# A gate product on rows that are not yet normalised

## The edit

The gate's weights are centred over the 256 features, once and early, by GpSimd. TensorE turns the rows of `acc`, not those of `x2n`, and multiplies them by the centred weights; VectorE multiplies the product by `rstd`, the row's inverse standard deviation, which gives the same logits since a row's mean drops out against centred weights. The statistics are made for all tiles and one square root and one reciprocal serve all five. ScalarE makes `x2n` from `acc` with scale `rstd` and bias `shift = -mean * rstd`, after the exponential. The filler products between the turned tiles are changed in number and PSUM bank.

```diff
--- before.py
+++ after.py
@@ -25,6 +25,7 @@
 ACT = mybir.ActivationFunctionType
 AX = mybir.AxisListType
 RMAX = bass.bass_isa.ReduceOp.max
+RADD = bass.bass_isa.ReduceOp.add
 
 N = 625
 H, D = 8, 32
@@ -254,6 +255,9 @@
         prob = sb("prob", [R, NT, NX])
         red = sb("red", [R, NT])
         logit = sb("logit", [R, NT, NX])
+        gate_sums = sb("gate_sums", [128, KC, NX])
+        gate_c = sb("gate_c", [128, KC, NX])
+        shift = sb("shift", [R, NT])
         den = sb("den", [R, NT])
         rank1 = sb("rank1", [R, NT, NX])
         tops = sb("tops", [R, 2, NT, NX])
@@ -337,6 +341,8 @@
             sem(n) for n in ("lin_ps", "lin_ready", "bvar_ready", "bstd_ready", "bn_ready"))
         mix_ps, mix_added = sem("mix_ps"), sem("mix_added")
         x2n_ready, x2T_ps, x2T_ready = sem("x2n_ready"), sem("x2T_ps"), sem("x2T_ready")
+        gate_summed, gate_centred, row_var, row_std_ready, shift_ready = (
+            sem(n) for n in ("gate_summed", "gate_centred", "row_var", "row_std_ready", "shift_ready"))
         gate_ps, logits_ready, exp_ready = sem("gate_ps"), sem("logits_ready"), sem("exp_ready")
         y_taken, fb2_in = sem("y_taken"), sem("fb2_in")
         sel_ready, rank_ps, place_ready, slots_ps, tokens_ready, dest_ready, meta_ready = (
@@ -481,6 +487,16 @@
             nc.gpsimd.partition_all_reduce(any_all[:, :], any_p[:, :], 128, RMAX).then_inc(flag_max, 1)
 
 
+            pool.wait_ge(wsmall_in, 64)
+            nc.gpsimd.partition_all_reduce(gate_sums[:, :, :].rearrange("p k e -> p (k e)"),
+                                           gatew_sb[:, :, :].rearrange("p k e -> p (k e)"), 128, RADD).then_inc(gate_summed, 1)
+            pool.wait_ge(gate_summed, 1)
+            then(nc.gpsimd.tensor_tensor(gate_sums[:, 0, :], gate_sums[:, 0, :], gate_sums[:, 1, :], ALU.add))
+            then(nc.gpsimd.tensor_scalar(gate_sums[:, 0, :], gate_sums[:, 0, :], 1.0 / C, None, ALU.mult))
+            nc.gpsimd.tensor_tensor(gate_c[:, :, :], gatew_sb[:, :, :], gate_sums[:, 0:1, :].to_broadcast([128, KC, NX]),
+                                    ALU.subtract).then_inc(gate_centred, 1)
+
+
             pool.wait_ge(tokens_ready, 1)
             pool.wait_ge(x2n_stored, 16 * NT)
             pool.wait_ge(pv_done, BURSTS)
@@ -628,18 +644,22 @@
             bn_std(1)
 
 
-            for u in range(NT + 1):
-                if u < NT:
-                    row_std(1, u)
-                if u >= 1:
-                    t = u - 1
-                    act.wait_ge(x2T_ps, t + 1)
-                    nc.scalar.copy(x2T[:, :, t * R:(t + 1) * R],
-                                   ps[:, t % 2, 0:KC * R].rearrange("p (m r) -> p m r", m=KC)).then_inc(x2T_ready, 1)
+            for t in range(NT):
+                act.wait_ge(x2T_ps, t + 1)
+                nc.scalar.copy(x2T[:, :, t * R:(t + 1) * R],
+                               ps[:, t % 2, 0:KC * R].rearrange("p (m r) -> p m r", m=KC)).then_inc(x2T_ready, 1)
+            act.wait_ge(row_var, 1)
+            nc.scalar.activation(std[0:R, :], mv[0:R, :, 1], ACT.Sqrt, bias=eps_c[0:R, :]).then_inc(row_std_ready, 1)
 
 
             act.wait_ge(logits_ready, 1)
             nc.scalar.activation(prob[:, :, :], prob[:, :, :], ACT.Exp).then_inc(exp_ready, 1)
+
+
+            act.wait_ge(shift_ready, 1)
+            for t in range(NT):
+                nc.scalar.activation(x2n[:, t, :], acc[:, t, :], ACT.Identity, bias=shift[:, t:t + 1],
+                                     scale=rstd[0:R, t:t + 1]).then_inc(x2n_ready, 1)
 
             act.wait_ge(meta_ready, 1)
             n_tiles = act.value_load(meta_i[0:1, XTILES:XTILES + 1], min_val=XTILES_MIN, max_val=XTILES)
@@ -707,27 +727,6 @@
                     if u < NT:
                         dve.wait_ge(ln_stats, u + 1)
                         nc.vector.bn_aggr(mv[0:R, u, :], stats[0:R, u, :]).then_inc(ln_var, 1)
-
-            def row_norm(src, dst, ready, layer, arrive, arrived):
-
-
-                for u in range(NT + 3):
-                    t = u - 3
-                    if u < NT:
-                        arrive(u)
-                    if t >= 0:
-                        dve.wait_ge(ln_std, layer * NT + t + 1)
-                        inverse = mark(nc.vector.reciprocal(rstd[0:R, t:t + 1], std[0:R, t:t + 1]))
-                    if u < NT:
-                        arrived(u)
-                        nc.vector.bn_stats(stats[0:R, u, :], src[:, u, :]).then_inc(ln_stats, 1)
-                    if t >= 0:
-                        seen(inverse)
-                        nc.vector.tensor_scalar(dst[:, t, :], src[:, t, :], mv[0:R, t, 0:1], rstd[0:R, t:t + 1],
-                                                ALU.subtract, ALU.mult).then_inc(ready, 1)
-                    if 0 <= u - 1 < NT:
-                        dve.wait_ge(ln_stats, layer * NT + u)
-                        nc.vector.bn_aggr(mv[0:R, u - 1, :], stats[0:R, u - 1, :]).then_inc(ln_var, 1)
 
 
             first_norm()
@@ -898,7 +897,17 @@
                 nc.vector.tensor_tensor(acc[:, t, :], acc[:, t, :], ps[0:R, MIX[t], 0:C],
                                         ALU.add).then_inc(mix_added, 1)
 
-            row_norm(acc, x2n, x2n_ready, 1, add_branches, lambda t: dve.wait_ge(mix_added, t + 1))
+            for u in range(NT + 1):
+                if u < NT:
+                    add_branches(u)
+                    dve.wait_ge(mix_added, u + 1)
+                    nc.vector.bn_stats(stats[0:R, u, :], acc[:, u, :]).then_inc(ln_stats, 1)
+                if u >= 1:
+                    dve.wait_ge(ln_stats, NT + u)
+                    last = nc.vector.bn_aggr(mv[0:R, u - 1, :], stats[0:R, u - 1, :])
+            last.then_inc(row_var, 1)
+            dve.wait_ge(row_std_ready, 1)
+            then(nc.vector.reciprocal(rstd[0:R, :], std[0:R, :]))
 
 
             def per_row(op_out, a, b, op):
@@ -906,7 +915,10 @@
 
             rank = cst_sb[0:R, CST_RANK:CST_RANK + NX].unsqueeze(1).to_broadcast([R, NT, NX])
             dve.wait_ge(gate_ps, 1)
-            then(nc.vector.tensor_tensor(logit[:, :, :], ps[0:R, 7, 0:NT * NX].rearrange("p (t e) -> p t e", t=NT),
+            step = mark(per_row(logit[:, :, :], ps[0:R, 5, 0:NT * NX].rearrange("p (t e) -> p t e", t=NT), rstd[0:R], ALU.mult))
+            nc.vector.scalar_tensor_tensor(shift[:, :], mv[0:R, :, 0], -1.0, rstd[0:R, :], ALU.mult, ALU.mult).then_inc(shift_ready, 1)
+            seen(step)
+            then(nc.vector.tensor_tensor(logit[:, :, :], logit[:, :, :],
                                          rows_sb[0:R, ROW_GB:ROW_GB + NX].unsqueeze(1).to_broadcast([R, NT, NX]),
                                          ALU.add))
             then(nc.vector.tensor_reduce(red[:, :], logit[:, :, :], AX.X, ALU.max))
@@ -1265,24 +1277,25 @@
 
 
 
-            keep_warm(10, 5)
+            pe.wait_ge(gate_centred, 1)
             for u in range(NT + 1):
                 if u < NT:
-                    if u:
-                        keep_warm(2, 5)
-                    pe.wait_ge(x2n_ready, u + 1)
+                    if u >= 2:
+                        keep_warm(1, 2)
+                        pe.wait_ge(x2T_ready, u - 1)
+                    pe.wait_ge(mix_added, u + 1)
                     for m in range(KC):
                         last = nc.tensor.transpose(ps[:, u % 2, m * R:(m + 1) * R],
-                                                   x2n[:, u, m * 128:(m + 1) * 128], ident[0:R, 0:R])
+                                                   acc[:, u, m * 128:(m + 1) * 128], ident[0:R, 0:R])
                     last.then_inc(x2T_ps, 1)
                 if u >= 1:
                     t = u - 1
                     pe.wait_ge(x2T_ready, t + 1)
                     for k in range(KC):
-                        last = nc.tensor.matmul(ps[0:R, 7, t * NX:(t + 1) * NX], x2T[:, k, t * R:(t + 1) * R],
-                                                gatew_sb[:, k, :], start=(k == 0), stop=(k == KC - 1))
+                        last = nc.tensor.matmul(ps[0:R, 5, t * NX:(t + 1) * NX], x2T[:, k, t * R:(t + 1) * R],
+                                                gate_c[:, k, :], start=(k == 0), stop=(k == KC - 1))
             last.then_inc(gate_ps, 1)
-            keep_warm(16, 5)
+            keep_warm(16, 2)
 
 
             pe.wait_ge(sel_ready, 1)
```

## The computation

```python
xn = _layernorm(x)                                  # (x - mean) / sqrt(var + eps)
x = x + _gnn(xn, edge_index, edge_weight, ...) + _mix(xn[None], ...)[0]
x = x + _ffn(_layernorm(x)[None], ...)[0]

# in _ffn, for the 625 rows xf:
logits = xf @ gate_w + gate_b                       # 256 x 8
probs = softmax(logits); top2_vals, top2_idx = top_k(probs, 2)
# out = sum over experts e of weight[e] * (gelu(xf @ W1[e] + b1[e]) @ W2[e] + b2[e])
```

## Baseline

| what | before |
|---|---|
| time, median of 3 | 213.73 us |
| profiled execution: its time, its span | 214.83 us, 212.9 us |
| TensorE busy | 181.6 us (85%) |
| VectorE busy | 132.7 us (62%) |
| ScalarE busy | 92.0 us (43%) |
| GpSimd busy | 65.3 us (31%) |
| mean granted TensorE clock | 0.983 |
| chain that ended last: scatters to the output | 23% of the span |
| chain that ended last: VectorE, all DMA, TensorE | 33%, 28%, 21% |

### Its profile

The page is one execution under the profiler, slowest core; times in us unless marked ns, Lnnn a source line. Parts: engine busy times, 40 slices in busy tenths (PEclk is TensorE's granted clock), DMA queues, the critical chain, the costliest instruction groups (busy, mean ns, idle before and its releaser), DMA issues.

```text
span 212.9 us, 4357 instructions
## 1 busy us (share of the span) xinstructions
PE 181.6 (85%) x1403; PEld 116.1 (55%) x1404; DVE 132.7 (62%) x384; ACT 92.0 (43%) x190; POOL 65.3 (31%) x76
## 2 busy tenths in 40 slices
PE   3979989997996989999887795789999999998550
PEld 2555545554563556567565574546776766655430
DVE  2776779999999796323656959534546543534510
ACT  3335475655474655110331350216647755664200
POOL 0188898101000000000000000630665545656522
PEclk9999999999999999999999999999999999999966
DMA  4839700000000000199910037220212431134430
GB/s 122 286 56 356 247 3 0 3 3 2 3 0 3 3 2 3 69 319 373 367 58 2 28 103 258 95 81 3 49 33 37 69 64 42 36 49 48 62 42 6
DMA packets 14458, 18.01 MB, mean 85 GB/s; under 512 B 2454, under 2 KB 11211, under 8 KB 14315
## 3 DMA queue, kind: packets, MB, share of 16 engines
q1 hardware_dynamic: 11323, 14.22, 20.2%
q0 software_dynamic: 2832, 3.51, 9.7%
q10 hardware_dynamic: 288, 0.07, 0.1%
HBM read 15.24 MB, written 3.12 MB: 86 GB/s over the span
## 4 chain that ended last, share of the span: by engine, by line
DVE 33%; DMA 28%; PE 21%; issue 11%; ACT 3%; POOL 1%; SPq 1%; POOLq 0%; DVEq 0%
DMA out_dram<-A_space,dest_i 23%; DVE arena L761 8%; DVE arena L752 5%; PE ps L1158 4%; PE ps L1232 4%; DVE arena L747 4%; PE ps L1218 4%; DMA x2n_rows<-y 2%; PE ps L1328 2%; DMA x_sb<-x_dram 2%; DVE ss L795 2%; DVE qk_space L788 2%; DMA gT<-x2n_rows,token_i 2%; ACT yT L561 2%; DVE acc L781 1%
## 5 line engine op out<-in xcount | busy, mean ns | idle before, releaser
L573 ACT ACTIVATE arena<-ps,ones_c 125x626 f32<-125x626 f32 x40 | 29.2, 783 | 19.4 <-PE ps L1141 19.4
L1343 PE MATMUL ps<-arena,hT_uT 128*128 x112 | 28.7, 402 | 3.8 <-DVE y_rows L1038 3.4
L505 POOL DMA_INDIRECT out_dram<-A_space,dest_i x14 | 22.2, 1587 | 31.2 <-DMA out_dram<-A_space,dest_i 23.3
L655 ACT ACTIVATE hT_uT<-ps,cols_sb 128x128 f32<-128x128 f32 x56 | 16.0, 368 | 29.5 <-PE ps L1336 29.5
L489 POOL DMA_INDIRECT gT<-x2n_rows,token_i x1 | 1.3, 1297 | 86.0 <-DVE token_i L1002 86.0
L1328 PE MATMUL ps<-arena,yT 128*128 x56 | 26.5, 597 | 0.6 <-issue 0.3
L1343 PEld LDWEIGHTS ps<-arena,hT_uT 128*128 128x128 f32 x112 | 21.1, 198 | 7.9 <-issue 5.4
L761 DVE TENSOR_TENSOR arena<-arena,w 128x630 f16<-128x630 f16 (+1 forms) x48 | 21.4, 486 | 0.0
L1165 PE MATMUL ps<-zeros 128*128 128x313 bf16 x107 | 18.4, 321 | 3.4 <-DMA cst_sb<-cst_dram 3.4
L650 ACT ACT_TABLE_LOAD x13 | 16.7, 1283 | 9.6 <-issue 8.9
L1141 PE MATMUL ps<-qkT 32*125 32x313 f32 x160 | 17.7, 473 | 0.8 <-ACT arena L573 0.8
(11 more groups left out here) (196 smaller groups left out, 269.6 us busy)
## 6 DMA issues: line engine op xcount, KB each, us to landing
arena<-fw_dram SPq DMA_DIRECT2D x16, 512.0 KB, 7.9
qk_space<-fb_dram SPq DMA_DIRECT2D x1, 1024.0 KB, 11.2
wqkv_sb<-wqkvT_dram SPq DMA_DIRECT2D x2, 384.0 KB, 4.9
x2n_rows<-y SPq DMA_DIRECT2D x5, 125.0 KB
out_dram<-acc SPq DMA_DIRECT2D x1, 625.0 KB
gw_sb<-gw_dram SPq DMA_DIRECT2D x2, 256.0 KB, 5.1
x_sb<-x_dram SPq DMA_DIRECT2D x2, 224.0 KB, 4.1
cst_sb<-cst_dram SPq DMA_DIRECT2D x1, 433.0 KB, 5.4
```

Of the source, the lines that this page charges most:

```text
L505: nc.gpsimd.indirect_dma_start(out=out[:, :], out_offset=bass.IndirectOffsetOnAxis(ap=dest_i[:, g:g + 1], axis=0), in_=y_all[:, g * C:(g + ...
L573: nc.scalar.activation(P[:, n % SLOTS, :, 0:HALF], ps[0:R, b:b + 2, 0:HALF], ACT.Square, bias=ones_c[0:R, 0:1]).then_inc(squares_ready, 1)
L1343: last = nc.tensor.matmul(ps[:, 3, 0:C], hT_t[:, m, :], arena[:, bass.ds(e * EXPERT + (KC * HID + m * C), C)], start=(m == 0), stop=(m == ...
```

## Forecast, written ahead of the run

A serial chain from the last rows' addition to the first expert tile was taken to bound the kernel; 3.3 us gained, nearly all given back by the later bias load, 0.1 to 0.3 lost: 214.0 us, range 211.2 to 215.4.

## On the chip

The edit cost 1.6% of the run time.

The changed kernel is slower: 219.02 us median against 214.34 us, and by the ratio 1.0165 times the time before (95% interval 1.0098 to 1.0231), some 3.5 us. The four executions took 217.33, 218.21, 219.83 and 220.84 us, and the ratio leaves out the last, which fell in a slower state of the core that now and then shows in either kernel, some per cent longer at a lower granted clock.

The account below looks back on a forecast made before the run.

Parts of the forecast that it names:

- The gate's path gets 3.3 us shorter: Between the last tile's addition and the logits: normalising leaves the chain, so the first reduction starts at 122.4 us, 3.3 earlier.
- The first store starts near 123.7: Stores of normalised rows: ScalarE's first tile follows the exponential, so the first store starts 3.5 us later than 120.17.
- About five engines are saturated by the stores: DMA from 121 to 135 us: three tenths, about 5 of 16 without a pause, read as five engines saturated.
- The bias load lands near 138.5: Load behind the stores: landing moves from 135.8 us to near 138.5 and becomes what the first expert copy waits for.
- The saving of 0.8 us for stores that come without gaps: Stores ahead of the bias load: coming without gaps, they take about 0.8 us off its 3.5 us shift.
- could then land near 134.5: First gather ahead of the first expert tile: issued at 134.48 us before and 3.32 long, it could land near 134.5.
- the strongest way to be slower: Gathers share the five engines with the bias load's end and push that load 2.3 us more, giving 216.2 us.
- the faster one at 210.4: Bias load not bound by the five engines, so the gate's gain stands whole, 210.4 us; chance 0.2.

## Afterwards

### Why the prediction was wrong

The main cause: the change starts the stores of the normalised rows 4.0 us later against the stage (3.5 us in absolute time), and these stores, of 125 rows each, run on so few DMA engines that they and the store of `acc` take 115 GB/s between them. The load of the experts' biases and the first gather then meet behind them, and land together at 139.6 and 139.79 us. The gather took 7.96 us in place of 3.32 and ate the 2.1 us that its earlier issue had won, and 2.5 more; TensorE, idle meanwhile, then ran its first product at half its clock, 1.19 us longer. Delaying the stores alone, in the kernel before, gave a loss of the same size (ratio 1.0189); cutting the stores so that they spread over more engines, in the changed kernel, turned the loss into a gain (0.9845).

Step by step:

- The gate's path gets 3.3 us shorter: right in mechanism. The reduction moved from 125.71 to 122.36 us, 3.35 us; measured against the first addition it is 2.83, since the stages ahead happened to run 0.52 us earlier in that profile.
- The first store starts near 123.7: right, 123.69.
- About five engines are saturated by the stores: right, though the view was misread. It doesn't show three tenths from 121 to 135 us without a break: it has nines from 128.9 to 132.2 us and threes again until 134.4. This reads as the bias load running beside the stores on the engines that they leave free, with only its end left to the few that were full. Under the stores of the changed kernel five packets were under way in 65% of the time, and 13 on the mean with the stores cut at row 112 of 125. The trace shows the share at three tenths before and after, and with the cut it rose to five to eight tenths and the bias load's time from issue to landing fell from 12.4 to 6.0 us. The Trainium skill, "DMA: Bandwidth & Descriptors", section "Why a DMA increments its semaphore by 16 and not by 1", states that a transfer runs on the largest number of engines up to 16 that divides the slowest dimension of both its sides; by that rule 125 rows give five engines and 112 give sixteen. The trace agrees, with three tenths of 16 engines at 125 rows and five to eight tenths at 112.
- The bias load lands near 138.5, 2.7 us later than before: wrong by 1.1. It landed at 139.6. The saving of 0.8 us for stores that come without gaps was there: their packets took 11.41 us from first to last, 12.17 before. But the load's end behind them took 3.1 us in place of 2.5, now that the gathers ran beside it, and its time from issue to landing grew from 11.2 to 12.4 us. VectorE's copy of the first turned tile waits for this load, and it had landed 23.6 us after the first addition, where the copy had started at 21.98 in the kernel before. So with this load even a gather of the old length would have left the copy 1.6 us late.
- The first gather "could then land near 134.5", at its old length of 3.32 us: this is the step that failed most. The prediction saw that the bias load would meet the gather, and charged it to the load alone. The gather paid as well: 2.1 us for the store of `acc` and 2.7 for the bias load, by the runs that took these away one after the other (7.96, 5.24 and 3.11 us). It landed at 139.79, about with the bias load. Gathers and load sharing the engines was named as the strongest way to be slower, at 216.2 us, but as a price for the load alone. Slower by over 1% got a chance of 0.10, and the stated range, 211.2 to 215.4 us, left out this way as well as the faster one at 210.4.
- The clock wasn't in the sum at all. A wait that gets longer is not free for TensorE: after 5.60 us of idle time its granted clock stood at 0.50 and the first up product took 3.17 us in place of 1.98. With 52 filler products in place of 7 in the gap the clock held at 1.00 and the first scatter came 1.1 us earlier in the profile. The Trainium skill, "TensorE: Matmul & The Clock Gate", Part 1, says that the low clock is the default and that activity lifts it; the trace agrees, 0.50 without the fillers and 1.00 with them. In the timed runs this share can't be seen: the ratio with the clock held was 1.0183 (1.0110 to 1.0256), against 1.0165 without.

The sum that should have been made, from the first addition to the first scatter: 2.1 us won on the gather's issue, 4.6 lost on its length, 1.4 lost behind its landing (10.88 us from landing to scatter before, 12.31 after), together 3.9 late. Of the 1.4, 1.19 are the first up product and 0.24 the turning of the tile (0.66 us in place of 0.42), both at the lower clock. Told by the copy of the first turned tile, it started 24.74 us after the first addition in place of 21.98, 2.76 late, of which the bias load's landing alone would have made 1.6. The measured ratio makes the whole 3.5 us.

What stays open is how the gather and the wide loads share one engine. The first gather's packets can't be told from those of the four gathers issued behind it, which landed within 0.9 us of it (139.79 to 140.69 us), where before the first three came 1.5 and 1.35 us apart. The runs show what each neighbour costs, not in which order the packets went. The cut stores weren't tried in the kernel before, so how much of the 3.3 us they win there is open too.

### What to carry to other kernels

Work that is off the critical path, as the normalised rows were once the gate no longer read them, may still feed a transfer; before it is moved back, follow the queue behind it to the first thing that somebody waits for. A DMA share that stays flat at a fraction can be a few engines that are full, as here: cutting the 125 rows at 112 was worth 3% between two kernels otherwise alike (0.9845 against 1.0165 times the time before). And when two transfers will overlap, charge the overlap to both.

### What the runs showed that was not expected

- An indirect gather of 128 rows, 3.1 to 3.3 us from issue to landing when alone, took 5.2 us beside a store of 625 KB on a few engines, 5.1 us when it was issued 2.1 us later into that store and the bias load, and 7.8 to 8.0 us beside both in the changed kernel.
- TensorE's granted clock can fall just as work resumes. With 30 filler products in place of 7 ahead of the first gathered tile it idled only 2.57 us, until 140.58 us. Its clock stood at 1.00 until 140.5, at 0.59 in the half microsecond behind and at 0.50 from 141.0, while the first tile was being multiplied; the up product took 3.01 us. Fillers that end ahead of the wait's end bought nothing visible there.
- GpSimd's preparation of the centred weights, from 47.9 to 58.5 us of the span with 0.7 us in the all-reduce itself, was done 60 us before TensorE first read them and cost the end nothing that the trace shows.
